# The down projection's operands replaced one inner pair at a time, with early sums, and x1's rows loaded ahead of the last residual

### What is the reference?

```python
# x: (1, 2048, 1024), Wqkv: (1024, 768), Wo: (256, 1024), HID 1024, INTER 2752
x = layernorm(x + attention(x, Wqkv, bqkv, Wo, bo))              # this x is "x1"
# W[k, n] = scales[g_idx[k], n] * (w4[k, n] - (z4[g_idx[k], n] + 1)), groups of 128 rows
Wg, Wu, Wd = dequant(gate), dequant(up), dequant(down)
h = silu(x @ Wg) * (x @ Wu)
x = layernorm(x + h @ Wd)                                        # eps 1e-5
```

### What does the change do?

Dequantised down weights are combined from their values in SBUF before any of them is stored, and four arrays (`wa`, `wb`, `wx`, `wc`) take the place of `wd` and `wt`. The operands of the third stage form a ring of three inner pairs: a window of pairs moves by one at some of the 32 steps, and one pair (512 columns) of one operand is loaded and split at a time, 13 fills for 11 pairs. GpSimd adds P1's, P6's and P7's shares to `y` as soon as they are there, and VectorE adds the corners from PSUM afterwards. The last four blocks of rows end in another order, and the last one is normalised in two halves by ScalarE and VectorE. In attention's last chunk, the first three blocks of x1's rows are loaded in front of the last residual's x.

```diff
-    def combine(self, pool, u):
+    def halves(self, pool, u):
         a, b = self.val[(u - 1) % 3], self.val[u % 3]
-        b11, b12, b21, b22 = a[:, 0:BANK], a[:, BANK:HID], b[:, 0:BANK], b[:, BANK:HID]
-        base = 3 * ((u - UNITS_IN) // 2)
-        for v in (u - 1, u):
-            pool.wait_ge(self.stored[v % 3], self.store_count(v) - 16)
-        pool.tensor_tensor(out=b11, in0=b12, in1=b11, op=ALU.subtract).then_inc(self.combined, 1)
-        pool.wait_ge(self.combined, base + 1)
-        pool.tensor_tensor(out=b12, in0=b22, in1=b12, op=ALU.subtract).then_inc(self.combined, 1)
-        pool.wait_ge(self.combined, base + 2)
-        pool.tensor_tensor(out=b22, in0=b22, in1=b11, op=ALU.subtract).then_inc(self.combined, 1)
-        pool.wait_ge(self.combined, base + 3)
-        pool.tensor_tensor(out=b21, in0=b21, in1=b22, op=ALU.subtract).then_inc(self.sums_made, 1)
-        pool.wait_ge(self.sums_made, base // 3 + 1 + (u == UNITS - 1))
-        for v in (u - 1, u):
-            pool.dma_start(self.d["wt"][v - UNITS_IN], self.val[v % 3][:, :]).then_inc(self.stored[v % 3], 16)
+        i = (u - UNITS_IN) // 2
+        if i:
+            pool.wait_ge(self.diff_out, 16 * i)
+        if u == UNITS - 1:
+            pool.wait_ge(self.zeroed, 1)
+        pool.tensor_tensor(out=self.diff[:, :], in0=a[:, BANK:HID], in1=a[:, 0:BANK], op=ALU.subtract
+                           ).then_inc(self.combined, 1)
+        pool.dma_start(self.d["wb"][i], b[:, :]).then_inc(self.stored[u % 3], 16)
+        pool.wait_ge(self.combined, 4 * i + 1)
+        pool.tensor_tensor(out=a[:, BANK:HID], in0=b[:, BANK:HID], in1=a[:, BANK:HID], op=ALU.subtract
+                           ).then_inc(self.combined, 1)
+        pool.dma_start(self.d["wx"][i], self.diff[:, :]).then_inc(self.diff_out, 16)
+        pool.wait_ge(self.combined, 4 * i + 2)
+        pool.dma_start(self.d["wa"][i], a[:, :]).then_inc(self.stored[(u - 1) % 3], 16)
+    def sums(self, pool, u):
+        b, i = self.val[u % 3], (u - UNITS_IN) // 2
+        pool.wait_ge(self.stored[u % 3], self.store_count(u) - 16)
+        pool.tensor_tensor(out=b[:, BANK:HID], in0=b[:, BANK:HID], in1=self.diff[:, :], op=ALU.subtract
+                           ).then_inc(self.combined, 1)
+        pool.wait_ge(self.combined, 4 * i + 3)
+        pool.tensor_tensor(out=b[:, 0:BANK], in0=b[:, 0:BANK], in1=b[:, BANK:HID], op=ALU.subtract
+                           ).then_inc(self.combined, 1)
+        pool.wait_ge(self.combined, 4 * i + 4)
+        pool.dma_start(self.d["wc"][i], b[:, :]).then_inc(self.stored[u % 3], 16)
...
+            if c == CHUNKS - 1:
+                self.dq.all_stored(sp, UNITS_EARLY)
+                gu.load_tokens(sp, 0)
+                for s in range(2):
+                    sp.wait_ge(self.xe_out[s], 32 * TT // 2)
+                gu.load_tokens(sp, 1)
+                gu.load_tokens(sp, 2)
...
-SETS = (2, 3, 3, 3)
-MOST = max(SETS)
...
+DEEP, VISITS = 3, 4
+INNER = SLOTS // 2
...
+def window(j):
+    visit, tp = divmod(j, TOKEN_PAIRS)
+    first = DEEP * tp // TOKEN_PAIRS + (DEEP * visit - 1 if visit else 0)
+    return range(first, first + DEEP - (not visit))
+RUNS = window(PAIRS - 1).stop
+def last_step(r):
+    return max(j for j in range(PAIRS) if r in window(j))
...
-FIRST_SPLIT = {"B11": 292, "T2": 294, "T1": 296, "B21": 299, "T3": 300, "T4": 301, "B22": 302}
...
+FIRST_SPLIT = {"B11": 298, "T2": 299, "T1": 300, "B21": 301, "T3": 302, "T4": 303, "B22": 304}
 FIRST_AFTER = {"T1": "P6", "B21": "P7", "T3": "R1", "T4": "R3", "B22": "P4"}
 USED_BY = {"B11": "P1", "B21": "P2", "B22": "P3", "T4": "P4", "T1": "P5", "T2": "P6", "T3": "P7"}
+SPLIT_AFTER = {2: 1, 3: 3, 4: 6}
+SPLITS = sorted([(at, 0, name) for name, at in FIRST_SPLIT.items()] +
+                [(position(USED_BY[name], HALVES, SPLIT_AFTER[r] if r in SPLIT_AFTER else last_step(r - DEEP)) + 4, r, name)
+                 for r in range(2, RUNS) for name in USED_BY])
...
+    def load_third(self, sp, r, name):
+        if r >= DEEP:
+            sp.wait_ge(self.td_in[name], 16 * (r - 1))
+            sp.wait_ge(self.ready, position(USED_BY[name], HALVES, last_step(r - DEEP)) + 1)
+        elif r == 0 and name in FIRST_AFTER:
             after = FIRST_AFTER[name]
             sp.wait_ge(self.ready, position(after, HALVES - 1, TILES if after[0] == "R" else TILES - 1) + 1)
-        src, half, col = {"B11": ("wd", 0, 0), "B21": ("wd", 1, 0), "B22": ("wd", 1, 1), "T1": ("wt", 0, 0),
-                          "T3": ("wt", 0, 1), "T4": ("wt", 1, 0), "T2": ("wt", 1, 1)}[name]
-        first, pairs = sum(SETS[:g]), SETS[g]
-        tiles = self.d[src].rearrange("(i h) p c -> h p i c", h=2)[half][:, first:first + pairs, bass.ts(col, BANK)]
-        sp.dma_start(self.td[name].bitcast(F32)[:, 1, 0:pairs, :], tiles).then_inc(self.td_in[name], 16)
+        src, col = {"B11": ("wa", 0), "T3": ("wa", 1), "B21": ("wb", 0), "B22": ("wb", 1), "T1": ("wx", 0), "T4": ("wc", 0),
+                    "T2": ("wc", 1)}[name]
+        first, s, runs = r % INNER, r % DEEP, 1 if r else 2
+        sp.dma_start(self.td[name].bitcast(F32)[:, 1, s:s + runs, :],
+                     self.d[src][first:first + runs, :, bass.ts(col, BANK)].rearrange("i p c -> p i c")
+                     ).then_inc(self.td_in[name], 16)
...
+    def third_hi(self, act, r, name):
+        t, s, runs = self.td[name], r % DEEP, 1 if r else 2
+        act.wait_ge(self.td_in[name], 16 * max(r, 1))
+        act.activation(t[:, 0, s:s + runs, :], t.bitcast(F32)[:, 1, s:s + runs, :], ACT.Copy).then_inc(self.td_hi_done, 1)
+    def third_lo(self, dve, r, name):
+        t, s, runs = self.td[name], r % DEEP, 1 if r else 2
+        dve.wait_ge(self.td_hi_done, splits_until(r, name))
+        dve.tensor_tensor(out=t[:, 1, s:s + runs, :], in0=t.bitcast(F32)[:, 1, s:s + runs, :],
+                          in1=t.bitcast(F32)[:, 0, s:s + runs, :], op=ALU.subtract).then_inc(self.td_lo_done, 1)
+    def third_split(self, pe, j, name):
+        r = window(j).stop - 1
+        pe.wait_ge(self.td_lo_done, splits_until(r if r > 1 else 0, name))
...
-            if last and j == TILES - 2:
+            if last and j == TILES - 1:
+                self.load_third(sp, 0, "T1")
                 self.dq.all_stored(sp, UNITS)
+                sp.wait_ge(self.dq.diff_out, 16 * INNER)
                 self.load_third(sp, 0, "B11")
                 self.load_third(sp, 0, "T2")
-            if last and j == TILES - 1:
-                self.load_third(sp, 0, "T1")
...
+            operands(j, ("B11", "T2"))
+            operands(j - 1, ("T4", "B22"))
+            operands(j, ("T1", "B21"))
...
-            if corner == "22":
-                pool.wait_ge(self.c22_done, full(jj))
-                y, e = self.y[2 * tp + 1][:, BANK:HID], self.u3[s]
-            elif corner == "21":
-                pool.wait_ge(self.c21_done, full(jj))
-                y, e = self.y[2 * tp + 1][:, 0:BANK], self.p1s[s]
+            if corner == "21":
+                pool.wait_ge(self.p1s_done, jj + 1)
+                if visit:
+                    pool.wait_ge(self.c21_done, full(jj - TOKEN_PAIRS))
+                n, y, e = 3 * j, self.y[2 * tp + 1][:, 0:BANK], self.p1s[s]
+            elif corner == "12":
+                pool.wait_ge(self.u2_done, full(jj))
+                if visit:
+                    pool.wait_ge(self.c12_done, jj - TOKEN_PAIRS + 1)
+                n, y, e = 3 * j + 1, self.y[2 * tp][:, BANK:HID], self.u2[s]
             else:
-                pool.wait_ge(self.c12_done, jj + 1)
-                y, e = self.y[2 * tp][:, BANK:HID], self.u2[s]
-            pool.wait_ge(self.y_sum, 3 * j if corner == "22" else 3 * j + 1 + (corner == "12"))
+                pool.wait_ge(self.u3_done, full(jj))
+                if visit:
+                    pool.wait_ge(self.c22_done, full(jj - TOKEN_PAIRS))
+                n, y, e = 3 * j + 2, self.y[2 * tp + 1][:, BANK:HID], self.u3[s]
+            pool.wait_ge(self.y_sum, n)
             pool.tensor_tensor(out=y, in0=y, in1=e[:, :], op=ALU.add).then_inc(self.y_sum, 1)
...
+        add(FIRST_PAIR, "21")
+        add(FIRST_PAIR, "12")
         for j in range(PAIRS):
             jj = FIRST_PAIR + j
-            g, tp, _ = of_pair(jj)
+            visit, tp = of_pair(jj)
             if j + 1 < PAIRS:
                 self.sums_first(pool, jj + 1)
-            if j:
-                add(jj - 1, "21")
-                add(jj - 1, "12")
             add(jj, "22")
             if j + 1 < PAIRS:
                 self.sums_last(pool, jj + 1)
-            if g == len(SETS) - 1 and tp:
+                add(jj + 1, "21")
+                add(jj + 1, "12")
+            if visit == VISITS - 1 and tp:
                 rstd(2 * tp - 2)
                 rstd(2 * tp - 1)
-        add(FIRST_PAIR + PAIRS - 1, "21")
-        add(FIRST_PAIR + PAIRS - 1, "12")
-        rstd(NKEY - 2)
-        rstd(NKEY - 1)
+        rstd(LAST_ROWS[2])
+        rstd(LAST_ROWS[3])
...
```

(119 more changed lines are left out.)

128 lines of the change are left out of this document (62 added, 66 removed).

### What does the profiler show before the change?

How to read it: one execution, slowest core, us unless ns; L and a number is a source line. 1 busy time by engine, 2 the same in 40 slices (tenths; PEclk the granted TensorE clock), 3 DMA queues, 4 the chain that set the end, 5 groups by cost and what they waited for, 6 DMA issues and landing times.

```text
span 1802.8 us, 21891 instructions
## 1 busy us (share of the span) xinstructions
PE 1690.4 (94%) x7680; PEld 1388.2 (77%) x7680; DVE 1284.6 (71%) x1677; ACT 599.9 (33%) x990; POOL 942.7 (52%) x887
## 2 busy tenths in 40 slices
PE   8999899968999999999999998998989899999995
PEld 7888677756888888878888776877768688787774
DVE  7567777845878876644777676868768776877865
ACT  4223233323533333223433232322243423423433
POOL 5232534762456463451246666566637465655675
PEclk9999999998999999999999998998999999999998
DMA  6666463674445554443544545545364512414232
GB/s 217 216 211 230 137 224 126 245 278 152 162 134 193 192 173 157 158 153 135 187 134 167 183 173 177 206 157 199 146 210 171 202 54 88 140 53 167 84 123 94
DMA packets 109677, 297.93 MB, mean 165 GB/s; under 512 B 10517, under 2 KB 34289, under 8 KB 103168
## 3 DMA queue, kind: packets, MB, share of 16 engines
q1 hardware_dynamic: 82048, 194.93, 30.9%
q0 software_dynamic: 27088, 98.45, 16.5%
q10 hardware_dynamic: 432, 3.15, 0.5%
HBM read 198.37 MB, written 98.38 MB: 165 GB/s over the span
## 4 chain that ended last, share of the span: by engine, by line
PE 54%; POOL 13%; DVE 11%; DMA 11%; issue 8%; ACT 2%; SPq 0%; DVEq 0%; POOLq 0%; ACTq 0%
PE ps L90 18%; PE ps L91 17%; PE ps L92 17%; DMA wd<-d_val 4%; POOL e_y L1450 2%; DVE c_s L1235 2%; POOL c_sf L1246 1%; DMA d_sz<-table_up,idx_in 1%; POOL c_sf L1250 1%; PE ps L1283 1%; DVE d_val L158 1%; DVE b_stats L542 1%; DVE b_neg_max L786 1%; POOL c_sf L1269 1%; DVE d_q L144 1%
## 5 line engine op out<-in xcount | busy, mean ns | idle before, releaser
L1235 DVE TENSOR_TENSOR c_s<-c_sf,c_s 128x512 fp32r<-128x512 f32 (+2 forms) x296 | 228.4, 772 | 138.6 <-ACT c_s L1229 134.4
L1229 ACT ACTIVATE c_s<-c_sf 128x512 fp32r<-128x512 f32 (+2 forms) x296 | 169.0, 571 | 395.1 <-PE ps L92 304.8
L90 PE MATMUL ps<-c_T,c_s 128*128 128x512 f32 x680 | 271.7, 400 | 29.2 <-DVE c_s L1235 29.2
L91 PE MATMUL ps<-c_T,c_s 128*128 128x512 f32 x680 | 269.5, 396 | 0.0
L92 PE MATMUL ps<-c_T,c_s 128*128 128x512 f32 x680 | 268.9, 395 | 0.0
L90 PE MATMUL ps<-c_B,c_s 128*128 128x512 f32 x528 | 207.7, 393 | 0.2 <-DVE c_s L1235 0.2
L91 PE MATMUL ps<-c_B,c_s 128*128 128x512 f32 x528 | 206.4, 391 | 0.0
L92 PE MATMUL ps<-c_B,c_s 128*128 128x512 f32 x528 | 206.4, 391 | 0.0
L90 PEld LDWEIGHTS ps<-c_T,c_s 128*128 128x128 f32 x680 | 130.3, 192 | 60.1 <-DVE c_s L1235 32.6
L1235 DVE TENSOR_TENSOR c_s<-c_wf,c_s 128x512 fp32r<-128x512 f32 x130 | 127.7, 982 | 56.8 <-ACT c_s L1229 55.8
L1450 POOL TENSOR_TENSOR e_y<-e_y,c_u 128x512 f32<-128x512 f32 x64 | 90.6, 1416 | 127.8 <-DVE c_u L1613 118.3
(11 more groups left out here) (184 smaller groups left out, 3844.5 us busy)
## 6 DMA issues: line engine op xcount, KB each, us to landing
c_wf<-w_in SPq DMA_DIRECT2D x42, 1024.0 KB, 7.4
hs<-c_h SPq DMA_DIRECT2D x88, 256.0 KB, 2.9
w_in<-d_val POOLq DMA_DIRECT2D x48, 448.0 KB, 6.7
c_hf<-hs SPq DMA_DIRECT2D x24, 768.0 KB, 4.8
wd<-d_val POOLq DMA_DIRECT2D x22, 512.0 KB, 6.9
wt<-d_val POOLq DMA_DIRECT2D x22, 512.0 KB, 3.8
e_T<-wt SPq DMA_DIRECT2D x12, 768.0 KB, 6.0
a_x_f<-xT SPq DMA_DIRECT2D x32, 256.0 KB, 6.7
```

The source lines that it names most:

```text
L90: pe.matmul(out, lhs[0], rhs[0], start=first, stop=False, skip_group_check=chained)
L91: pe.matmul(out, lhs[0], rhs[1], start=False, stop=False, skip_group_check=chained)
L1229: act.activation(self.s_hl[b % 4][:, 0, 0:depth(jj), :], src, ACT.Copy).then_inc(self.shi_done, 1)
L1235: dve.tensor_tensor(self.s_hl[b % 4][:, 1, 0:k, :], src, self.s_hl[b % 4][:, 0, 0:k, :].bitcast(F32), ALU.subtract).then_inc(self.slo_done, 1)
```

### How long did it take before?

| what | value |
|---|---|
| time, median of 3 (lowest to highest) | 1801.3 us (1800.95 to 1804.62) |
| profiled execution: its time, its span | 1804.67 us, 1802.8 us |
| busy: TensorE, VectorE, ScalarE, GpSimd | 1690.4, 1284.6, 599.9, 942.7 us |
| matmuls in the span; in an undisturbed 20 us of the third stage | 7680; 90 |
| window 1300 to 1320 us: TensorE busy, matmuls, granted clock | 14.80 us, 54, 0.83 |
| longest wait of ScalarE in 1290 to 1345 us (for the load of `e_B` from `wd`) | 12.4 us |
| VectorE busy in 20 us: first visit (from 1360), later visits (from 1460) | 16.32, 13.45 us |
| VectorE's low part of one operand, three pairs at once (128x1536), 1413 to 1438 us | 1.75 to 2.25 us |
| granted clock in 400 to 420 us | 0.62 |
| stores of x1's third chunk (`x_scratch<-b_x`): issued from, for | 388.39, 5.09 us |

### What was predicted before the run?

TensorE was taken to bound the kernel, with its matmul count unchanged; gains of 10 (load), 12 (exchanges), 5 (entry) and 4 us (end) sum to 31 us, discounted to 27, giving 1774 us, between 1760 and 1788.

### Faster or slower?

Run time went down by 1.2%.

The changed kernel takes 1780.96 us (1777.56 to 1781.59), the kernel before 1801.57 us: ratio 0.9878, 95% interval 0.9861 to 0.9896, so 20.6 us faster. The profiled execution has a span of 1779.8 us.

A forecast was written before the change was run, and what follows sets the result against it.

The forecast's parts named there:

- the entry to the third stage: Entry to the third stage: ScalarE stood 12.4 us for B11's load; splitting B11 six products later wins 5 us.
- The exchanges of operands: Third stage: replacing one inner pair at a time hides loads and splits, winning 12 us of 18.7 us lost.
- The early sums: Third stage: VectorE now waits for GpSimd's early sums, given no term of its own; at the end they help win 4 us.
- the 7 us left over in the third stage: Third stage: of 18.7 us lost at exchanges, 7 us stay, for 13 fills, a busy VectorE and its waits for early sums.
- the 4 us taken off for new collisions of VectorE and GpSimd: Whole kernel: the summed gain of 31 us is discounted to 27 us for new collisions of these two engines.
- the way to the other side: Third stage: early sums late in all 32 steps, VectorE stalls, each step loses 1 us, 1806 us; chance of slower 0.06.
- The load ahead of the residual: Attention's last chunk: x1's rows, requested after the stores ending at 393.5, land near 402.5; 9 us plus 1 us for the clock.
- The end: After the last products: early sums and a last block of rows halved between two engines and two queues win 4 us.

### Why the prediction came out inside its range, and which steps failed

The forecast was 1774 us, 27 us faster, between 1760 and 1788; measured were 1780.96 us, 20.6 us faster. The direction and the range were right, but by luck: a gain that the forecast did not have (about 26 us) and a loss that its sum did not have (about 37 us) largely cancelled.

**The main cause, missed.** The change is faster because of its new dequantisation of the down weights. With that part alone (sums made from the values in SBUF, one slot of each pair stored once, the first operand of the third stage loaded and split later) the kernel took 1767.9 us instead of 1801.87 us, 34.0 us faster. In the kernel before, four windows of 25 us held 77, 67, 75 and 75 matmuls instead of 112, at a granted clock of 0.80 to 0.86, together about 34 us; with that part alone every window from 900 us up to the third stage is full. The forecast saw the last of the four, at the entry to the third stage. It laid that one to the late load of the first operand, and the trace agrees: ScalarE stood 12.4 us for it and VectorE 10.8 us behind that. It put 5 us on it, where 37 missing matmuls are about 8 us. The step that failed is that it gave the second half of the gated products no term at all: the other three windows, 117 matmuls or about 26 us, stood there. In the first of them GpSimd waited 10.0 us for a raw store to land and its S sums for TensorE's weights stood behind it; in the next two VectorE waited 13.1 and 12.0 us for a slot whose two stores had to be through. Over the half GpSimd waited 70.4 us for raw stores, and VectorE 28.0 us for slots, which the page before had shown: VectorE idle 46.1 us before L158, which fills a slot, 28.0 us of it put down to the store `wt<-d_val`. Only moving the combination behind the last S sum of its step, raw stores kept, won 5.4 us and left VectorE's wait at 27.2 us; all four windows stayed short (82, 81, 80 and 75 matmuls), so GpSimd's place in the order alone was not the cost. No run took the new order of stores apart from the units' new columns and the later operand, so the 34.0 us belong to the three together. The Trainium skill, "DMA: Bandwidth & Descriptors", section "Anatomy of one DMA", puts a transfer issued by GpSimd at about 2.0 us fixed plus its bytes, mostly for the receipt that the last byte is written; by that page, as an estimate, a 512 KB store takes 3.2 us. The trace of before has medians of 3.8 us (`wt`) and 6.9 us (`wd`): the first is near the page's figure, the second twice it.

**The exchanges of operands, right in kind.** The forecast gave 12 us for replacing one inner pair at a time instead of a whole set. With this ring of operands but the old sums and end the kernel took 1750.36 us, without the ring 1763.13 us: 12.8 us. The two traces put 7.7 us of that into the third stage (450.2 to 442.5 us), nearly all into its two middle visits (119.8 and 119.1 us became 115.2 and 114.9 us), and 3.6 us ahead of it, which the ring cannot have won. So the mechanism is right and the size lies between 8 and 13 us. TensorE's waits for its weights' low part in this stage fell from 11.4 to 2.6 us.

**The early sums, wrong.** Their cost was booked within the 7 us left over in the third stage and the 4 us taken off for new collisions of VectorE and GpSimd; as the way to the other side the forecast also named that they would come late in every one of the 32 steps and take 1 us from each. The total came out near that, the pattern did not. With the old sums and the old end the kernel took 30.6 us less than the change, although the old end is 6.4 us longer, so the sums cost about 37 us; the traces have 34.4 us in the third stage. Of these, 22.5 us are in the first visit of 8 steps, 3.5 us in the 16 steps of the two middle visits (0.2 us per step) and 8.3 us in the last 8 steps. In the first visit GpSimd's early addition needs the rows of `y`, whose load stood one step too late in the queue: it waited for them 26.5 us, and the S sums for TensorE's weights stood behind it. Loading them one step earlier alone brought 17.8 us (1763.21 us); in the traces the first visit fell from 110.9 to 93.4 us, TensorE's waits for the weights there from 13.8 to 3.5 us, and the other visits stayed as they were. The rest is that VectorE, in order, and the product P3 on TensorE now wait for GpSimd's addition to the last corner of `y`. TensorE's waits for this corner are 14.9 us in the whole stage and 14.7 us with the rows early, and are gone with the old sums. Why the last visit, where the statistics of the finished rows run beside the sums, lost so much more than the middle ones was not tested.

**The load ahead of the residual, right in kind, its landing too early.** The forecast had 10 us, from the first 1 MB of x1's rows being usable about 9 us after a request at 393.5 us. Alone the moved load was worth 5.6 us (1796.24 against 1801.87 us), 4.3 to 9.5 us by the interval, and TensorE's wait fell from 16.0 to 8.4 us. The step that failed is the landing time: in that run the transposes came 11.5 us after the load's issue (11.8 us in the changed kernel), where it was 8.6 us in the kernel before. The forecast took the end of the issuing of x1's stores, 393.5 us, for their end; these four stores of 512 KB took a median of 9.7 us to land, so the moved load ran beside them. That this is what made it slower fits the traces and was not tested. Nothing shows that x, coming later, gave anything back.

**The end, a little better.** Forecast 4 us, measured 6.4 us (19.1 to 12.7 us after the last matmul).

The dequantisation and the load measured 34.0 and 5.6 us alone and 37.0 us together (1800.17 to 1763.13 us), so they add up to within 2.6 us. With the ring, 12.8 us, and the early sums and the new end, 30.6 us the other way, that makes 19.2 us. The change itself measured 20.6 us; the 1.4 us between are the two medians of the kernel before, 1801.57 and 1800.17 us.

### What carries over to other kernels?

Before costing a change, read the number of matmuls in equal windows over every stretch that a touched function runs in, not only where the change is meant to act: four short windows were the largest gain here, and three of them had no term. When a sum is moved earlier, move the loads of everything that it reads as well, and ask which in-order engine now waits for it; here a late addition that nobody in that chain waited for was cheaper than an early one. A loss per step need not be the same in every step: read it visit by visit. A slot that is stored raw, changed in place and stored again is taken for two landings; where the sums allow it, combine first and store once.

### What did the runs show of the hardware?

- The clock makes short stalls dearer. In the kernel before TensorE stood 7.57 us and went on at 1117.08 us; from 1117 to 1121 us the granted clock was 0.50 (1.2 of 2.4 GHz) and it started 9 matmuls, one each 0.43 us, where one each 0.23 us is usual. Over the 25 us from 1100 us the granted clock was 0.80, and 45 matmuls, about 10 us, were missing.
- The same 512 KB store took a median of 6.9 us to land for `wd` and 3.8 us for `wt` from the same queue. No 1 MB load of `c_wf` was in flight beside any of the 22 `wt` stores, and one was beside 18 of the 22 `wd` stores; no run set the two apart.
- VectorE's low part of a 128x384 block took 0.54 to 0.56 us in the third stage of the kernel after wherever no instruction of GpSimd ran beside it (47 times). All 64 that took over 0.7 us, up to 1.65 us, had begun while one ran, and ended 0.41 to 0.42 us after it. The Trainium skill, "SBUF — State Buffer", section "SBUF: two separate sides", has a port pair that VectorE (with two SBUF inputs) and GpSimd hold one at a time, for a whole instruction; these durations agree, and no run here took GpSimd's work away to prove it.
